# Two transformer layers with cross-attention: where the fifth and sixth unit's value products stand in TensorE's order, and who copies the seventh unit's transposes

### Which function is being tuned?

```python
def _gqa_forward(hidden_state, encoder_hidden_state, mask, Wq, bq, Wk, bk, Wv, bv, Wo, bo, gamma, beta):
    q = hidden_state @ Wq + bq                  # 32 heads of 16
    k = encoder_hidden_state @ Wk + bk          # 8 key heads of 16
    v = encoder_hidden_state @ Wv + bv
    q = q.reshape(b, l, KVH, GROUPS, HD).transpose(0, 2, 3, 1, 4)
    k = k.reshape(b, s, KVH, HD).transpose(0, 2, 1, 3)
    v = v.reshape(b, s, KVH, HD).transpose(0, 2, 1, 3)
    scores = jnp.einsum('bkgld,bksd->bkgls', q, k) / sqrt(HD) + mask[:, :, None, :, :]
    attn = jax.nn.softmax(scores, axis=-1)
    out = jnp.einsum('bkgls,bksd->bkgld', attn, v)
    out = out.transpose(0, 3, 1, 2, 4).reshape(b, l, H) @ Wo + bo
    x = out + hidden_state
    mu = jnp.mean(x, axis=-1, keepdims=True)
    var = jnp.var(x, axis=-1, keepdims=True)
    return (x - mu) * jax.lax.rsqrt(var + EPS) * gamma + beta
```

### What was edited?

In TensorE's program, the 24 value products of units 4 and 5 (`heads1_out(1, 0)`) leave their place behind the last unit's transposes. The 16 for key tiles 0 and 1 now stand after the seventh unit's second transpose group (u = 6, n = 1), the 8 for tile 2 after its third. Of the seventh unit's copies, tile 0 goes from ScalarE to VectorE and tile 2 from VectorE to ScalarE; each list keeps its length. VectorE's `heads1_lo(0)` (the low part of the first two head groups' output) moves from the end of turn u = 5 to turn u = 7, behind `sums1_inverse(1)`.

```diff
-PT_ACT = [(u, t) for u in range(len(UNITS)) for t in range(NT) if t == 0 or t == 2 and u % 4 == 3]
+PT_ACT = [(u, t) for u in range(len(UNITS)) for t in range(NT)
+          if t == 0 and u != LAST - 1 or t == 2 and (u % 4 == 3 or u == LAST - 1)]
 PT_DVE = [(u, t) for u in range(len(UNITS)) for t in range(NT) if (u, t) not in PT_ACT]
@@ TensorE
-            def heads1_out(jp, a):
+            def heads1_out(jp, a, part=range(NT)):
...
-                for t in range(NT):
+                for t in part:
                     wait_probs(pe, first, t)
                     wait_probs(pe, first + 1, t)
...
                     if u == 4 and n == 1:
                         sums1_turn(0)
-                if u in (2, 4, LAST):
-                    heads1_out(*{2: (0, 0), 4: (0, 1), LAST: (1, 0)}[u])
+                    if u == LAST - 1 and n == 1:
+                        heads1_out(1, 0, range(0, 2))
+                if u in (2, 4):
+                    heads1_out(0, u // 2 - 1)
+                if u == LAST - 1:
+                    heads1_out(1, 0, range(2, 3))
             sums1_turn(1)
             heads1_out(1, 1)
             out1_first()
@@ VectorE
             for u in range(len(UNITS)):
                 if u == LAST:
                     sums1_inverse(1)
+                    heads1_lo(0)
...
                 probs1_out(u, 2)
-                if u == 5:
-                    heads1_lo(0)
             heads1_norm(1)
```

### What does the profiler show before the change?

One profiled execution on the slowest core, in us unless ns is written; L12 is line 12 of the kernel. 1 busy time (PEld: TensorE's weight loads), 2 busy tenths in 40 slices (PEclk: granted clock), 3 DMA queues, 4 the chain that ended last, 5 costly groups with the idle time before them and its releaser, 6 DMA issues.

```text
span 326.1 us, 5408 instructions; the slowest of 8 cores (323.6 to 326.1 us)
## 1 busy us (share of the span) xinstructions
PE 305.7 (94%) x1830; PEld 266.4 (82%) x1830; DVE 241.3 (74%) x528; ACT 214.1 (66%) x497; POOL 130.7 (40%) x145
## 2 busy tenths in 40 slices
PE   3988899999999999999999999999999999899981
PEld 3965898899889889879988998898898789876751
DVE  1575679768586876796877685868878699689955
ACT  3376578657467847556676574677777599479951
POOL 0238727167066226124441670662245830180000
PEclk9999799999999999999999999999999999999997
DMA  7995693463433471531634634335727477320001
GB/s 198 309 299 149 211 255 135 157 238 131 177 129 132 138 280 61 198 129 49 240 130 156 231 144 171 130 131 153 257 84 252 152 210 215 85 103 0 2 2 29
DMA packets 11723, 50.95 MB, mean 156 GB/s; under 512 B 1544, under 2 KB 2008, under 8 KB 6976
## 3 DMA queue, kind: packets, MB, share of 16 engines
q1 hardware_dynamic: 11312, 50.45, 46.9%
q10 hardware_dynamic: 128, 0.11, 0.1%
q0 software_dynamic: 256, 0.03, 0.1%
HBM read 50.33 MB, written 0.23 MB: 155 GB/s over the span
## 4 chain that ended last, share of the span: by engine, by line
PE 77%; DVE 11%; DMA 4%; ACT 4%; issue 2%; POOL 1%; SPq 1%; DVEq 0%; ACTq 0%; POOLq 0%
PE bank L856 44%; PE bank L891 11%; PE bank L895 5%; PE bank L953 4%; DMA w_raw<-in_w 4%; PE bank L1086 4%; PE bank L935 3%; DVE p_all L1734 2%; DVE w_split L1360 2%; ACT p_all L788 2%; PE bank L955 2%; PE bank L915 1%; POOL w_split L418 1%; DVE w_raw L1741 1%; PE bank L1190 1%
## 5 line engine op out<-in xcount | busy, mean ns | idle before, releaser
L418 POOL TENSOR_TENSOR w_split<-w_raw,w_split 128x512 fp32r<-128x512 f32 x68 | 88.7, 1332 | 41.9 <-ACT w_split L502 23.0
L502 ACT ACTIVATE w_split<-w_raw 128x512 fp32r<-128x512 f32 x164 | 90.8, 626 | 3.4 <-DMA w_raw<-in_w 3.2
L856 PE MATMUL bank<-ctx_s,w_split 128*128 128x376 f32 x384 | 74.7, 341 | 0.9 <-DVE w_split L1360 0.9
L856 PE MATMUL bank<-w_split,ctx_s 128*128 128x512 f32 (+1 forms) x288 | 71.4, 396 | 1.5 <-DVE w_split L1360 1.5
L1360 DVE TENSOR_TENSOR w_split<-w_raw,w_split 128x512 fp32r<-128x512 f32 x96 | 66.3, 732 | 2.2 <-ACT w_split L502 2.1
L856 PEld LDWEIGHTS bank<-ctx_s,w_split 128*128 128x128 f32 x384 | 66.2, 191 | 1.9 <-DVE w_split L1360 1.2
L856 PEld LDWEIGHTS bank<-w_split,ctx_s 128*128 128x128 f32 (+1 forms) x288 | 52.5, 186 | 13.7 <-DVE w_split L1360 2.2
L409 POOL DMA_DIRECT2D v_s<-vbias_s x8 | 4.6, 569 | 73.1 <-DVE v_s L1360 73.1
L523 ACT ACTIVATE p_all<-bank,nmax 112x376 f32<-112x376 f32 x32 | 18.2, 571 | 17.5 <-DVE nmax L1381 17.5
L891 PE MATMUL bank<-w_split,hb_s 128*112 128x512 f32 x96 | 27.5, 403 | 0.7 <-POOL w_split L418 0.6
L530 ACT ACTIVATE pT_s<-bank 128x336 fp32r<-128x336 f32 x32 | 14.4, 449 | 20.3 <-PE bank L935 20.3
(11 more groups left out here) (142 smaller groups left out, 517.3 us busy)
## 6 DMA issues: line engine op xcount, KB each, us to landing
w_raw<-in_w SPq DMA_DIRECT2D x36, 1024.0 KB, 5.4
w_raw<-in_w SPq DMA_DIRECT2D x24, 256.0 KB, 4.6
q_row<-in_qrow SPq DMA_DIRECT2D x9, 224.0 KB, 6.1
bo<-in_rows SPq DMA_DIRECT2D x1, 896.0 KB, 20.5
p_all<-in_first SPq DMA_DIRECT2D x2, 443.5 KB, 4.7
p_all<-in_first SPq DMA_DIRECT2D x1, 887.0 KB, 8.9
bo<-in_gb SPq DMA_DIRECT2D x1, 448.0 KB, 7.7
p_all<-in_pick SPq DMA_DIRECT2D x1, 264.0 KB, 7.8
```

The costliest lines, as they stand in the source:

```text
L418: pool.tensor_tensor(lo, full, f32(hi), ALU.subtract).then_inc(w_lo_pool, 1)
L502: act.activation(hi, full, ACT.Copy).then_inc(w_hi, 1)
L856: mm = pe.matmul(out, l(a), r(b), start=(i == 0 and k == 0), stop=(i == len(pairs) - 1 and k == len(PASSES) - 1))
```

### How fast was the old version?

| | |
|---|---|
| median of 3 runs | 328.12 us (327.76 to 363.03) |
| profiled execution | 327.89 us, span of its slowest core 326.1 us |
| spans of the 8 cores | 323.6 to 326.1 us |
| TensorE busy | 305.7 us (94%) |
| VectorE busy | 241.3 us (74%) |
| ScalarE busy | 214.1 us (66%) |
| granted TensorE clock, 290 to 320 us | 1.00 |
| TensorE / VectorE / ScalarE busy in 305 to 310 us | 4.93 / 4.61 / 5.00 us |
| TensorE / VectorE / ScalarE busy in 310 to 315 us | 3.74 / 3.35 / 3.23 us |

### Did it help?

Run time stayed within half a per cent, down by 0.39%.

The changed kernel takes 326.82 us, the kernel before 327.89 us (medians of 20 executions each). The medians include five and two slow executions (344 us and more; in the changed kernel's, cores of one die showed a lower granted clock); without them they are 326.56 and 327.83 us, and it is on these that the ratio of 0.9961 rests, with a 95% interval of 0.9948 to 0.9974. That is 1.28 us less (327.89 x 0.0039), between 0.85 and 1.71 us. The profiled execution took 326.50 us with a span of 324.7 us on its slowest core; the spans of the 8 cores are 322.1 to 324.7 us.

A forecast was written before the change was run, and what follows sets the result against it. The prediction took TensorE's two waits for bank copies as the bound. Moving products into them takes 1.28 us off the chain, less 0.3 us delay: about 1.0 us, from 327.9 to 326.9 us, 8 in 10 between 326.2 and 327.7.

The forecast's parts named there:

- The waits are room on TensorE, and the products fit them: TensorE waits 0.78 us before the seventh unit's third transpose group and 0.48 before the last unit's transposes; products take 1.34 us.
- both pauses: TensorE's waits for VectorE's copy (0.78 us) and ScalarE's copy (0.48 us), into which the change puts the products.
- how late the last unit's transposes begin: On TensorE: 310.42 us plus products and third group gives 312.36 against 312.28 us, some 0.1 us later, perhaps 0.3.
- the 1.28 us of the chain: Share of the 24 products of units 4 and 5 in the chain that ended last, after 312.28 us; the change removes it.
- changes between kinds of matmul: On TensorE before the last unit's transposes: could raise their delay from some 0.1 us to perhaps 0.3 us.
- No copy should hold them longer: Last unit's transposes: VectorE copies tile 0 by about 311.7 us, tile 1 by 312.3; ScalarE copies tile 2 by about 312.6.
- The moved low part: On VectorE: the low part that moves is needed only by the output projection, over 3 us later.
- The way to a slower time: Products delay third group and last unit's transposes, ScalarE's tile 2 copy blocks the last unit's first copy: 328.4 us.

### Why was the prediction right, and where its sum was off?

The kernel got faster by 1.28 us (0.85 to 1.71 us by the interval of the ratio), 327.89 to 326.82 us in medians. The main cause is that the 24 value products of units 4 and 5 now run while TensorE would otherwise wait for two copies out of its transpose banks. Before, they stood behind these waits, where the chain that ended last ran on TensorE alone (from 312.28 us on; up to there it ran over ScalarE's exponentials and its copy). Between the seventh unit's first two transpose groups and the output projection the same 75 matmuls took 6.96 us, with TensorE idle for 1.26 us of them, and now take 5.57 us without idle time. With the products moved alone, the copies left as they were, the stretch was 5.57 us too and the kernel took 0.9954 of its time (0.9937 to 0.9971): the products' move is the whole cause within what can be measured.

**The waits are room on TensorE, and the products fit them.** This step of the prediction was right. It counted 0.78 and 0.48 us of waiting, ahead of the seventh unit's third group and of the last unit's transposes, and 1.34 us of products. From start to start the waits were larger, 0.85 and 0.55 us: the eight transposes' successor started 0.87 us after them once nothing held it, and 1.72 us after them before; the four of the third group took 0.53 us instead of 1.08. That is 1.40 us of room, for products of 0.89 and 0.52 us, 1.41 together. So the last unit's transposes began 2.81 us behind the first row of the stretch, and 2.80 us before.

**The first wait must be filled; the split itself was not needed.** The prediction put the products into both pauses. With all the products behind the third group, the first wait came back at 0.78 us and the stretch was 6.29 us, 0.72 us more than with the change (one execution, 327.60 us). With all of them ahead of the third group it was 5.56 us (one execution, 325.82 us), as good as split: what counts is that products fill the first wait, and those too many for it only shift the third group into the second.

**The term that was mis-sized: how late the last unit's transposes begin.** The prediction allowed 0.1 to 0.3 us there and subtracted the larger from the 1.28 us of the chain, which gave 1.0 us. The delay was 0.01 us. The lower figure came of taking TensorE as free at 310.42 us, the modelled end of a row, where it was free at 310.35 (309.48 + 0.87), and of adding whole durations: 0.60 us for four transposes that take 0.53 from start to start; against these, the products in two runs took 1.41 us and not 1.34. The other 0.2 us stood for changes between kinds of matmul, and no row was named for them; splitting the products cost 0.14 us (1.41 instead of 1.27 us), which the waits had room for. And the products' removal was worth more than 1.28 us: the stretch from the last unit's transposes to the output projection went from 4.16 us (312.28 to 316.44) to 2.76 us (312.25 to 315.01), 1.40 us less. Of these, 1.27 us are the products, and 0.07 and 0.06 us the transposes ahead of and behind them, which no longer border on products.

**That the forecast came so close is in part luck.** It said 326.9 us, and 326.82 us was measured; but its gain was 1.0 us, and the trace's is 1.39 us. Taken from 327.89 us, that would have been 326.50 us, which is what the profiled execution of the changed kernel took. The whole times alone can't tell 1.0 from 1.39 us, as both lie between 0.85 and 1.71 us.

**"No copy should hold them longer": true, but the reason given was not needed.** The prediction let VectorE take over tile 0 because ScalarE was still at its exponentials. With the old copies and the products moved, ScalarE's copy ended at 311.73 us and TensorE was multiplying until 311.88, 0.15 us later. That is the distance from the copy's end to the transposes in the kernel before, too, so the old copy was ready just in time. The new order of the copies, with VectorE's low part moved and the products at their old place, took 0.38 us off the stretch (6.58 us), and next to the products nothing: 5.57 us with and without it. Both shorten the same second wait. What the new order brings beside the products is slack: with it alone, the last unit's first weight load started 2.30 us after the first row of the stretch (309.66 to 311.96), and with the whole change it starts 2.81 us after (309.44 to 312.25). By the whole time the copies' part can't be told from no change (ratio 0.9991, 0.9978 to 1.0005).

**The moved low part.** The low part of the first two head groups was said to be needed only by the output projection, over 3 us later. After the change VectorE starts it at 312.25 us, 2.76 us before that projection, and no wait for it appears.

**The way to a slower time.** The prediction named 328.4 us for the case that the products hold back the third group and that ScalarE's late copy of tile 2 stands in front of the last unit's first copy. The third group started at 311.20 us in both traces, and ScalarE's copy of tile 2 ran from 311.84 to 312.38 us, after which ScalarE stood idle for 0.51 us until the last unit's first group was ready for it. Neither happened.

A reader can find this place by the rule in the Trainium skill, Perfetto Trace Analysis, section "Optimization Strategy": look for the gaps between slices on the engine that limits the stretch, and for the semaphore that ends each. The trace agrees: the gaps here were 0.78 and 0.48 us, ended by VectorE's and ScalarE's copies, and filling them brought the whole 1.39 us.

### What carries over to other kernels?

Work that is ready early and stands late in a busy engine's program is worth its full duration if it can go where that engine waits (here 1.39 us for products of 1.27 us); measure the room from start to start and not by the idle time in brackets, and place the work so that the first wait is filled too: all 24 products behind the first wait left 0.67 us of the 1.39. Before also making the wait shorter, ask whether what fills it has made that pointless: two measures on one wait don't add up. Where the whole kernel's time scatters by as much as the gain, the length of the changed stretch on the engine that sets the pace decides: here it repeated within 0.02 us on all 8 cores and told 5.57 from 6.29 and 6.58 us, while single executions of one kernel differed by 2 us and more.

### What did the runs show of the hardware that had not been expected?

Each run of value products costs something beside its instructions. Runs of 8, 16 and 24 took 0.52, 0.89 and 1.27 us from start to start: 0.047 us for each instruction and some 0.15 us for the run. The neighbours pay too. Twelve transposes took 1.27 us ahead of products (312.28 to 313.55) and 1.20 us ahead of other transposes (312.25 to 313.45); the two sums' transposes took 0.35 us behind products (314.82 to 315.17) and 0.29 us behind other transposes (313.45 to 313.74). The weight loads show where it goes. The products load weights 32 columns wide, all other matmuls here 112 or 128, and behind a run of products the load of the next kind starts only after 0.36 us in which nothing that the profile shows holds it. Between transposes and sums' transposes there is no such pause. The kernel before, then the kernel after:

```profile
313.54 0.92 PEld L1268 LDWEIGHTS bank<-w_raw,v_wide 128*32 128x32 f32 x24
314.82 0.20 PEld L1281 LDWEIGHTS bank<-ident,q_sb 112*128 112x128 f32 x2 [0.36 <-issue]
```

```profile
312.25 1.16 PEld L1252 LDWEIGHTS bank<-ident,p_all 112*128 112x128 f32 x12 [0.36 <-issue]
313.36 0.24 PEld L1282 LDWEIGHTS bank<-ident,q_sb 112*128 112x128 f32 x2
```

Splitting the 24 costs 0.14 us this way (1.41 instead of 1.27 us), which the room in the waits paid. The Trainium skill, TensorEngine Tiling (Array Packing), section "Key Properties", states that a change of the tiling mode drains TensorE. The trace agrees with it, by the 0.36 us pause of the weight loads and the 0.06 to 0.15 us at the border of two kinds; that the drain is the mechanism was not tested by itself.

The copy by VectorE that ended the first wait set TensorE going about the same time after its own start wherever TensorE was idle: 0.68 us in the kernel before (310.52 to 311.20) and with the new order of copies alone (310.69 to 311.37), 0.67 us with all products behind the third group (310.88 to 311.55). After the change the third group starts 0.71 us behind that copy (310.49 to 311.20), so the 16 products ended at nearly the moment when the copy was ready. That is also why one run of all 24 there gained nothing more (5.56 us of stretch against 5.57): its last 8 products waited for the same copy.
